# One-core attention and feed-forward kernel: scores in 64-row tiles with a shared constant mask product, three banks for each kind of score, values and sums of a batch adjacent, and a new order of the opening loads

**Trace summary.** One profiled execution on the slowest core, in us unless ns is written; L12 is line 12 of the kernel. 1 busy time (PEld: TensorE's weight loads), 2 busy tenths in 40 slices (PEclk: granted clock), 3 DMA queues, 4 the chain that ended last, 5 costly groups with the idle time before them and its releaser, 6 DMA issues.

```text
span 421.6 us, 5046 instructions
## 1 busy us (share of the span) xinstructions
PE 370.3 (88%) x1801; PEld 259.4 (62%) x1801; DVE 240.8 (57%) x363; ACT 186.7 (44%) x305; POOL 154.1 (37%) x152
## 2 busy tenths in 40 slices
PE   0799989767989999999999998876799999999894
PEld 0697633222468788887889873322257878888682
DVE  0237774653454658999250688555343266999415
ACT  2845824244271336676024394424442045767200
POOL 3213773365583002335023074526757000232400
PEclk9999986898898999999999999879899999999998
DMA  7941543001121643437048055000322024343002
GB/s 246 384 151 47 212 144 119 2 2 34 69 85 50 235 155 108 148 104 244 30 132 267 2 199 201 27 3 2 107 94 99 2 99 149 105 145 115 11 0 100
DMA packets 20698, 46.72 MB, mean 111 GB/s; under 512 B 2626, under 2 KB 8642, under 8 KB 19266
## 3 DMA queue, kind: packets, MB, share of 16 engines
q1 hardware_dynamic: 19666, 46.06, 31.4%
q10 hardware_dynamic: 1008, 0.35, 0.4%
HBM read 36.31 MB, written 2.10 MB: 91 GB/s over the span
## 4 chain that ended last, share of the span: by engine, by line
PE 74%; DVE 11%; POOL 5%; issue 4%; ACT 2%; DMA 1%; ACTq 1%; DVEq 0%; POOLq 0%
PE bank L1090 9%; PE bank L1089 9%; PE bank L910 7%; PE bank L888 5%; DVE mx L729 5%; PE bank L889 5%; PE bank L890 5%; PE bank L1119 4%; PE bank L992 4%; PE bank L1120 4%; PE bank L895 4%; PE bank L995 3%; PE bank L954 3%; PE bank L1094 2%; POOL slots L633 2%
## 5 line engine op out<-in xcount | busy, mean ns | idle before, releaser
L1089 PE MATMUL bank<-arena,wf 128*128 128x512 f32 x176 | 68.5, 389 | 0.0
L1090 PE MATMUL bank<-arena,wf 128*128 128x512 f32 x176 | 68.5, 389 | 0.0
L497 ACT ACTIVATE slots<-bank 128x512 f32<-128x512 f32 x64 | 34.5, 601 | 53.8 <-PE bank L977 53.7
L633 POOL TENSOR_SCALAR_AFFINE_SELECT slots<-slots 128x512 f32<-128x512 f32 x64 | 39.1, 635 | 47.9 <-ACT slots L497 47.9
L729 DVE TENSOR_REDUCE mx<-bank 128x4 f32<-128x512 f32 x64 | 41.1, 684 | 24.1 <-PE bank L954 24.1
L526 ACT ACTIVATE wf<-stage 128x512 fp32r<-128x512 int32 x32 | 20.0, 633 | 57.6 <-PE bank L1094 39.8
L749 DVE RECIPROCAL nrm<-bank 128x128 f32<-128x128 f32 x32 | 28.2, 924 | 29.7 <-PE bank L995 29.7
L653 POOL TENSOR_TENSOR xc<-slots,xc 128x512 fp32r<-128x512 f32 x8 | 11.0, 1373 | 78.8 <-ACT xc L543 78.8
L1090 PEld LDWEIGHTS bank<-arena,wf 128*128 128x128 f32 x176 | 33.0, 188 | 6.9
L1089 PEld LDWEIGHTS bank<-arena,wf 128*128 128x128 f32 x176 | 33.0, 188 | 6.9
L845 DVE SCALAR_TENSOR_TENSOR slots<-slots 128x512 f32<-128x512 f32 x22 | 32.7, 1485 | 0.8
(11 more groups left out here) (143 smaller groups left out, 810.9 us busy)
## 6 DMA issues: line engine op xcount, KB each, us to landing
stage<-in_gu_q_dram SPq DMA_DIRECT2D x22, 512.0 KB, 3.7
stage<-in_dn_q_dram SPq DMA_DIRECT2D x10, 512.0 KB, 3.3
stage<-in_cond_w_dram SPq DMA_DIRECT2D x4, 1024.0 KB, 7.6
raw<-in_cond_w_dram SPq DMA_DIRECT2D x4, 1024.0 KB, 8.6
arena<-slots SPq DMA_DIRECT2D x16, 256.0 KB, 2.4
xres<-in_xT_dram SPq DMA_DIRECT2D x8, 256.0 KB, 4.0
stage<-in_c_w_dram SPq DMA_DIRECT2D x2, 1024.0 KB, 4.9
out_dram<-slots SPq DMA_DIRECT2D x8, 256.0 KB, 5.0
```

Source lines behind the costliest of these rows:

```text
L497: nc.scalar.activation(slots[:, n, :], bank[ST_BANK[n % 4]][:, :], ACT.Exp, scale=QK_SCALE).then_inc(s_exp, 1)
L633: nc.gpsimd.affine_select(out=p, in_=p, compare_op=ALU.is_ge, fill=0.0, base=0, pattern=[[0, GROUPS], [1, S]], channel_multiplier=-1).then ...
L1089: mm(ps[w][:, :], wt[:, w, k, :], xb[:, 0, k, :], start=(k == 0), stop=False)
L1090: mm(ps[w][:, :], wt[:, w, k, :], xb[:, 1, k, :], start=False, stop=(k == KB - 1))
```

**Timings so far.**

| what | before |
|---|---|
| median of 3 runs (lowest to highest) | 423.46 us (422.5 to 425.14) |
| the profiled execution: its own time / its span | 423.36 us / 421.6 us |
| granted TensorE clock, mean | 0.952 |
| busy: PE, DVE, ACT, POOL | 370.3, 240.8, 186.7, 154.1 us |
| chain that ended last: PE, DVE, POOL, issue | 74%, 11%, 5%, 4% |
| DMA, first two slices of 10.5 us | 246 and 384 GB/s |

**Task.**

```python
h = einsum('bsi,boi->bso', x, cond_weight[ids1])        # one 512x512 adapter per sequence, out of 8
q, k, v = h @ wq.T, h @ wk.T, h @ wv.T                  # 32 query heads, 8 key/value heads, 16 wide
q, k = rope(q), rope(k)
s = where(k_pos <= q_pos, q @ k.T / 4, NEG)             # the further chunk masks admit all 128 keys here
x = x + (softmax(s) @ v) @ wo.T
y = x @ W.T + b + 2 * (x @ A[ids2]) @ B[ids2]           # shared weight plus a rank-16 adapter
x = x + qlinear(silu(qlinear(y, gate)) * qlinear(y, up), down)   # int weights, width 1376, rank-32 part
```

**Patch.** Opening: the constants no longer come first. `keep_warm` reads a tile that VectorE sets to one instead of the loaded identity, and 12 instead of 3 such products open the kernel. The first adapter comes in four parts with a semaphore each, its product goes part by part, the inputs of batches 1 to 3 and the mask are loaded from the ScalarE queue, and the other constants after the first adapter. The splits of the projection weights are spread between those of the conditioned input.

First scores: a product of 64 rows of two constants (`maskr`) starts each bank, and a product of 64 rows of queries and masked keys adds to it; two banks at a time, one from each half of the rows. The filling by `mask_rows` is gone, and queries are split by one instruction for all 128 rows instead of three, masked keys by one instead of two. The low part of the keys moves from VectorE to GpSimd.

Banks: first scores go round three banks instead of two, turned scores round three instead of four. Order: `values` is split into `values` and `sums`, the wait for the reciprocals moves to `sums`, both second parts are issued ahead of `turn_max`, and bank 0 is copied out one exponential sooner.

```diff
-S_BANK = (2, 3)
-ST_BANK = (4, 5, 6, 7)
+S_BANK = (2, 3, 4)
+ST_BANK = (5, 6, 7)
...
-PER_PAIR = (2, 3, 2, 2)
...
-EVACUATE_AT = 5
+EVACUATE_AT = 4
...
-WARM = (3, 2, 2, 6, 4, 10)
+WARM = (12, 2, 2, 3, 4, 10)
...
-                    for b in range(NB):
+                    a = sp.value_load(ids_sb[0:1, 0:1], min_val=0, max_val=ADAPTERS - 1)
+                    for k in range(KB):
+                        sp.dma_start(adapter[0][0][:, H * k:H * k + H],
+                                     cond_w[bass.ds(a, 1), :, H * k:H * k + H].rearrange("a p n -> p (a n)")
+                                     ).then_inc(s_w0[k], 16)
+                    for b in range(1, NB):
                         load_adapter(0, b)
-                        if b + 1 < NB:
-                            load_x(0, b + 1)
                     for k in range(KB):
...
+                    sp.wait_ge(s_rawp[KB - 1], 16)
...
         def _(act):
-            for dst, src in ((rope[:, :, :], rope_tab), (eyef[:, :], eye),
-                             (keyrow[:, :], key_rows), (maskf[:, 0, :], mask_q), (maskf[:, 1, :], mask_k),
-                             (scale[:, :], scales), (bias2[:, :], c2_b)):
-                act.dma_start(dst, src).then_inc(s_const, 16)
+            for b in range(1, NB):
+                act.dma_start(xres[:, :, S * b:S * b + S], xT[0, :, :, S * b:S * b + S]).then_inc(s_x[b], 16)
+            for dst, src in ((keyrow[:, :], key_rows), (maskf[:, 0:S], mask_q), (maskf[:, S:2 * S], mask_k)):
+                act.dma_start(dst, src).then_inc(s_mask, 16)
 
...
-            def mask_rows(dst, t, which):
-
-                other = slice(64 - 64 * t, 128 - 64 * t)
-                nc.scalar.activation(dst[other, :, :].rearrange("p j (b n) -> p (j b) n", b=NB),
-                                     maskf[other, which:which + 1, :].broadcast_to([64, GROUPS * NB, S]),
-                                     ACT.Copy).then_inc(s_mrows, 1)
+            nc.scalar.activation(maskr[:, :, :].rearrange("p a n -> p (a n)"), maskf, ACT.Copy).then_inc(s_maskr, 1)
+            act.wait_ge(s_w0[KB - 1], 16)
+            for dst, src in ((rope[:, :, :], rope_tab), (eyef[:, :], eye),
+                             (scale[:, :], scales), (bias2[:, :], c2_b)):
+                act.dma_start(dst, src).then_inc(s_const, 16)
 
...
+                    project_hi(1)
...
+                    if i == 0 and 1 <= k < 3:
+                        project_hi(k + 1)
...
-                def k_masked(t):
+                def k_masked(g):
 
                     act.wait_ge(s_khi, i + 1)
-                    for g in range(4):
-                        nc.scalar.activation(sk[t][64 * t:64 * t + 64, g, :], f(khi[64 * t:64 * t + 64, :]), ACT.Copy,
-                                             scale=keyrow[64 * t:64 * t + 64, g:g + 1]).then_inc(s_km, 1)
+                    nc.scalar.activation(sk[:, g, :], f(khi[:, :]), ACT.Copy, scale=keyrow[:, g:g + 1]).then_inc(s_km, 1)
 
                 def q_hi(j):
 
                     act.wait_ge(s_rope, i * GROUPS + j + 1)
-                    nc.scalar.activation(qh[j].bitcast(F32R), slots[:, 4 + j, :], ACT.Copy).then_inc(s_qh, 1)
-                    for t in range(2):
-                        nc.scalar.activation(sq[64 * t:64 * t + 64, t, j, :], slots[64 * t:64 * t + 64, 4 + j, :],
-                                             ACT.Copy).then_inc(s_qhi, 1)
+                    nc.scalar.activation(sq[:, j, :], slots[:, R_SLOT[1 + j], :], ACT.Copy).then_inc(s_qhi, 1)
 
                 k_hi()
-                k_masked(0)
-                q_hi(0)
-                k_masked(1)
-                for j in range(1, GROUPS):
+                for g in range(4):
+                    k_masked(g)
+                for j in range(GROUPS):
                     q_hi(j)
...
-                    act.wait_ge(s_pused, i * 8 + 2 * b + 2)
+                    act.wait_ge(s_vals, i * 8 + 2 * b + 2)
...
+                pool.wait_ge(s_khi, i + 1)
+                nc.gpsimd.tensor_tensor(slots[:, 2, :].bitcast(F32R), slots[:, 2, :], f(khi[:, :]),
+                                        ALU.subtract).then_inc(s_klo, 1)
...
-            dve.wait_ge(s_const, 16 * 7)
+            nc.vector.memset(warm[:, :], 1.0).then_inc(s_warm, 1)
+            dve.wait_ge(s_const, 16 * 4)
...
-                n = FIRST
+                todo = iter(range(FIRST, len(ORDER)))
+
+                def read_next(count):
+                    for _, n in zip(range(count), todo):
+                        read(n)
+
                 for b in range(NB):
-                    for pair in range(4):
-                        for _ in range(PER_PAIR[pair]):
-                            if n < len(ORDER):
-                                read(n)
-                                n += 1
-                        if b and pair:
-                            for j in ((0, 1), (2, 3), ())[pair - 1]:
-                                reciprocal(b - 1, j)
+                    read_next(2)
+                    read_next(2)
+                    read_next(1)
+                    for at in (0, 2):
+                        if b:
+                            reciprocal(b - 1, at)
+                            reciprocal(b - 1, at + 1)
+                        read_next(2)
...
+                    if i == 0 and b == 0:
+
+                        for k in range(KB):
+                            pe.wait_ge(s_w0[k], 16)
...
-                    b, j, t = s // 8, s % 8 // 2, s % 2
+                    b, j = s // 8, s % 8 // 2
                     n = ORDER.index(("scores", s))
-                    ps = bank[S_BANK[n % 2]]
                     if b == 0:
-                        pe.wait_ge(s_mrows, (i + 1) * 4)
-                        pe.wait_ge(s_km, i * 8 + 4 * t + 4)
-                        pe.wait_ge(s_qhi, i * 8 + 2 * j + t + 1)
-                    bank_read(n)
-                    mm(ps[:, :], sq[:, t, j, S * b:S * b + S], sk[t][:, :, S * b:S * b + S],
-                       start=True, stop=True).then_inc(s_S, 1)
+                        pe.wait_ge(s_maskr, 1)
+                        pe.wait_ge(s_km, i * 4 + 4)
+                        pe.wait_ge(s_qhi, i * GROUPS + j + 1)
+                    tokens = slice(S * b, S * b + S)
+                    for r in range(2):
+                        rows = slice(64 * r, 64 * r + 64)
+                        bank_read(n + r)
+                        mm(bank[S_BANK[(n + r) % 3]][:, :], maskr[rows, 0, :], maskr[rows, 1:2, :].broadcast_to([64, GROUPS, S]),
+                           start=True, stop=False)
+                    for r in range(2):
+                        rows = slice(64 * r, 64 * r + 64)
+                        mm(bank[S_BANK[(n + r) % 3]][:, :], sq[rows, j, tokens], sk[rows, :, tokens],
+                           start=False, stop=True).then_inc(s_S, 1)
 
...
-                    ps = bank[ST_BANK[s % 4]]
+                    ps = bank[ST_BANK[s % 3]]
...
-                    if s >= 4:
-                        pe.wait_ge(s_exp, i * 32 + s - 3)
+                    if s >= 3:
+                        pe.wait_ge(s_exp, i * 32 + s - 2)
...
+                    pe.wait_ge(s_p, i * 32 + 8 * b + 4 * c + 4)
+                    for m in range(PAIRS):
+                        last = mm(bank[0][32 * m:32 * m + 32, :], vpad[:, b, 2 * m + c, :],
+                                  slots[:, ST_ORDER.index(2 * m + c), :],
+                                  start=(c == 0), stop=(c == 1), tile_position=(0, 32 * m))
+                    last.then_inc(s_vals, 1)
+
+                def sums(b, c):
+
                     if c == 0 and b:
                         pe.wait_ge(s_rec, i * 16 + 4 * b)
-                    pe.wait_ge(s_p, i * 32 + 8 * b + 4 * c + 4)
-                    for m in range(PAIRS):
-                        mm(bank[0][32 * m:32 * m + 32, :], vpad[:, b, 2 * m + c, :], slots[:, ST_ORDER.index(2 * m + c), :],
-                           start=(c == 0), stop=(c == 1), tile_position=(0, 32 * m))
...
+                pe.wait_ge(s_cos, i * ROT + 2)
+                keep_warm(WARM[2], 5)
+                for s in range(0, 8, 2):
                     scores(s)
-                    if s % 2 and s < 7:
-                        keep_warm(WARM[3], 4)
+                    if s < 6:
+                        keep_warm(WARM[3], 5)
...
+                def pair(b, p):
+                    scores_turned(8 * b + 2 * p)
+                    scores_turned(8 * b + 2 * p + 1)
+
+                for b in range(NB):
+                    pair(b, 0)
+                    issue_next(2)
+                    pair(b, 1)
+                    issue_next(2)
+                    if b:
                         values(b - 1, 1)
-                    if pair == 3:
-                        values(b, 0)
+                        sums(b - 1, 1)
+                    issue_next(1)
+                    pair(b, 2)
+                    issue_next(2)
+                    pair(b, 3)
```

(111 more changed lines are left out.)

14 lines of the change are left out of this document (2 added, 12 removed).

**Outcome.** The kernel now needs 5.6% less time.

The changed kernel takes 401.51 us (median of 4 runs, 399.12 to 405.43) against 424.3 us before (4 runs, 422.5 to 426.28): the ratio is 0.9443 with a 95% interval of 0.9369 to 0.9517, so 5.6% faster. The execution that was profiled took 405.43 us, the longest of the four, at a granted TensorE clock of 0.961 against 0.971 to 0.983 in the others; its span of 402.6 us is therefore 19.0 us under that of before, where the medians are 22.8 us apart. Runs more than 1.5% above the fastest of their kernel count as slow (here the one of 405.43 us) and are left out of the ratios, and in the experiments out of the medians.

What follows compares the result with a forecast made beforehand. The prediction saw two limits: an opening held by the constants' load, and attention where DVE and PE take turns waiting. It reckoned 423.5 - 8 - 12 = 403.5 us, range 394 to 413.

Steps and rivals of the forecast that it cites:

- an earlier opening: Opening: warm products need no constant, so the block that began at 15.02 us should begin near 7; 8 us gained.
- attention: Attention batches: the changed order saves about 2.4 us per full batch, two and a half batches a half, 12 us in all.
- Sums that start while VectorE still reads maxima: Attention, ahead of the first reciprocals, where DVE idled 1.60 us: values and sums start during the maxima; 0.7 us per batch.
- Values no longer behind the reciprocals: Attention, value products of 1.94 us that began after the reciprocals: only the sums now wait; 1.7 us per full batch.
- The tiles: First scores: two 64-row products finish together in 0.50 us, so a pair with mask products costs PE about the same.
- the way to a slower kernel, row halves one after the other: First scores: row halves run in sequence, 64 more products of 0.4 us each; slower case about 434 us, chance 0.04.
- the other one: Same slower case, attention: three banks make turned scores wait for exponentials; some 5 us of waits counted in that case.

**Why the prediction was right, and which of its terms were off.**

The forecast was 403.5 us (394 to 413), 8 us from an earlier opening and 12 from attention; measured were 401.51 us against 424.3.

**The main cause is the order of values, sums and maximum on TensorE.** In the four batches of attention with scores, reciprocals and values in full or in large part (1 and 2 of each half), 11.6 of the 19.0 us between the two profiled spans were gained. These batches take 52.3 us before and 40.7 after; with that order alone put into the kernel before they take 42.9, and with that order alone undone in the changed kernel 53.5. The times of the kernels go the same way: the order alone gave 414.77 us beside 423.29 for the kernel before (with an interval that just reaches no change), and the changed kernel with the order undone took 417.28 instead of 401.5. VectorE and TensorE had taken turns: TensorE waited for the maxima before it made the sums that VectorE needed for the reciprocals, and then for the reciprocals before it made the next values.

The prediction counted 0.7 + 1.7 us for a batch, in two and a half batches of each half, 12 us in all. The gain was 11.6 us in batches 1 and 2, 0.4 in batch 0 and 0.2 in batch 3, so its size was right; the parts were not.
- Sums that start while VectorE still reads maxima: counted 0.7 us. The first reciprocals start 5.88 us into batch 1 before and 4.79 after, 1.1 us earlier. With only the second parts of values and sums moved back behind the turned maximum, batch 1 grew by 1.14 and 1.15 us.
- Values no longer behind the reciprocals: counted 1.7 us, beside a row in which the value products (four in the code, counted as eight there) lasted 1.94 us. This step was right in its place and incomplete in its reason: it took all of that for work. From the start of the values to the next batch it took 3.23 us before, at a granted clock of 0.57; at full clock (1.00) the same values and sums take 1.86. In the changed kernel 0.99 us are left behind the reciprocals, so 2.2 us were gained: about 0.9 us because one set of values left the path (at full clock the next products start 0.88 us after a set of values), and 1.4 us because the products that stayed ran at 2.4 GHz. Four warm products put into the old wait, with nothing moved, alone took 1.43 and 1.76 us off batch 1 of the two halves. Over the four batches they took 3.8 of the 11.6 us, so the clock is about a third of the gain there and the wait the rest. The Trainium skill, "TensorE: Matmul & The Clock Gate", section "HAM oscillation — how this bites in real kernels", describes the pattern: waits between bursts of products make the next burst start at the lower clock. This case's trace agrees in part, with 0.57 behind the wait before and 1.00 in the changed kernel; with the order undone in the changed kernel, a wait of 1.59 us at the same place left the clock at 1.00 in batch 1 of both halves.

**The opening was counted as 8 us, and its stage became 6.6 us shorter.** That is the mean over all traces (projections end at 42.37 instead of 48.96 us); put alone into the kernel before, the opening gave 419.32 us, 4.0 under it. The step assumed that conditioning could begin near 7 us. It begins at 8.12 to 9.22 in the new opening's traces, held by the first adapter's load (a part of 256 KB issued from 3.18 us on landed after a median of 6.1 us), against 14.81 to 16.21 with the old opening. The inputs of the later sequences had been issued ahead of it from the other queue, from 0.82 us, and the mask beside it, from 3.56 us. The Trainium skill, "DMA: Bandwidth & Descriptors", section "Issuing engines are not separate DMA queues", says that loads from several engines share the same 16 DMA engines and that spreading them only saves time at the issue; that agrees with the late landing, though no run here tried the other order. From its start the conditioning then takes 16.2 instead of 15.1 us, since the parts come slower than they are used.

**The tiles were counted as nothing, and what they are worth is not shown apart from noise.** A pair of first scores with its two mask products starts at 63.68 and is through to the next products at 64.14, 0.46 us, where two 128-row products took 0.66 (71.50 to 72.16): the way to a slower kernel, row halves one after the other, did not come up. Nor did the other one: turned scores waited 2.9 us in all for exponentials with three banks, 2.5 with four. Kernels with the new opening and the old order took 417.28 us with the new tiles and 419.32 with the old ones, but of the 5.0 us between their two traces 2.3 lie in the stretch between the attention of the first half and the scores of the second, which is the same in both. The stage from the projections to the first turned scores is 1.1 us shorter in the first half with the new tiles and 0.2 longer in the second (means over all traces). ScalarE's 29 us of saved work is nearly all off the path. The Trainium skill, "TensorEngine Tiling (Array Packing)", section "Key Properties", says that different tiles of the array can work in parallel, and the 0.23 us from pair to pair are that.

The last batch, where no scores are left, gained nothing in the first half (12.53 and 12.53 us). Its chain goes through exponential, selection and normalisation on ScalarE and GpSimd for 3.7 us and for most of the rest through TensorE, whose products from 91.01 to 94.00 us ran at a granted clock of 0.57 in the changed kernel. In the run with the second parts moved back behind the turned maximum they ran at 1.00, and the batch took 11.09 us in both halves. From the last sums to the end (output product, second conditioning, feed-forward) the kernel kept its time (113.47 and 113.52 us).

So the forecast was close in part by luck: the opening fell short of its term, attention made up its sum out of parts of other sizes, one of them the clock, and single runs of the kernel before lie up to 11 us apart (419.27 to 430.72).

**What to carry to other kernels.**

Where two engines feed each other in turn, put the products that the other engine waits for ahead of the one that waits for it, and hang a wait on the first instruction that truly needs it: here the values do not need the reciprocals, only the sums that overwrite their bank do. Price such a wait with what stands behind it at the clock it then gets; compare the duration of the same product elsewhere in the trace (1.94 against 1.06 us here) before taking it as work. An engine that loses 29 us of busy time off the path, as ScalarE did here, gives almost nothing.

**What the runs showed of the hardware that was not expected.**

- Short gaps were enough for the lower clock: before, the value products behind a gap of 1.23 us, on an engine that had been busy for 7.18 of 10.50 us, ran at 0.57. It was not the same each time. With the order undone in the changed kernel, the same products ran at 1.00 behind a wait of 1.59 us in batch 1 of both halves; the second of these batches took 14.00 instead of 12.46 us because its earlier products, behind a wait of 1.25 us for the maxima, ran at 0.53.
- A VectorE instruction on 128x26 elements took 3.57 us before, beside a GpSimd fill of 3.51 us that began at the same moment; in the changed kernel, where the fill had ended 16 us earlier, the same instruction took 0.18 us. That stretch left the opening's chain; the constant that the instruction waits for is still on it.
- The row of maxima, which is stored by DMA, can hold up the first turned scores of batch 1 in the first half: TensorE waited 1.29 and 2.46 us for it in two traces of the changed kernel, and 2.94 with the order alone in the kernel before. There its store was issued 3.0 us after the row was written, behind other loads in the same queue (written by 64.71 us, issued from 67.69).
